# A selective-scan decoder layer: start of the scan in halves, another split of the scan's work between GpSimd, ScalarE, VectorE and TensorE

**Trace summary.** How to read it: one execution, slowest core, us unless ns; L and a number is a source line. 1 busy time by engine, 2 the same in 40 slices (tenths; PEclk the granted TensorE clock), 3 DMA queues, 4 the chain that set the end, 5 groups by cost and what they waited for, 6 DMA issues and landing times.

```text
span 177.9 us, 4272 instructions; the slowest of 8 cores (176.2 to 177.9 us)
## 1 busy us (share of the span) xinstructions
PE 162.9 (92%) x1584; PEld 114.7 (64%) x1584; DVE 126.1 (71%) x274; ACT 110.3 (62%) x267; POOL 68.3 (38%) x108
## 2 busy tenths in 40 slices
PE   7798999497999998899899899999899999999994
PEld 2355376263746664345676467777686989979894
DVE  2593539999999999985569892887028971657362
ACT  2568869999994695202688767595666556215320
POOL 6298167958999968980283000000000000000000
PEclk9999699999999999999999999999999999999999
DMA  3980799722223341056431000000000000000000
GB/s 77 163 224 4 148 300 297 269 85 33 84 100 89 88 116 46 16 106 167 42 89 39 11 13 4 1 4 1 6 4 0 4 3 4 2 14 7 0 0 15
DMA packets 7785, 11.89 MB, mean 67 GB/s; under 512 B 2491, under 2 KB 5077, under 8 KB 7381
## 3 DMA queue, kind: packets, MB, share of 16 engines
q1 hardware_dynamic: 7357, 11.43, 25.4%
q10 hardware_dynamic: 408, 0.20, 0.5%
HBM read 10.46 MB, written 0.16 MB: 60 GB/s over the span
## 4 chain that ended last, share of the span: by engine, by line
PE 49%; issue 9%; ACT 7%; DVE 6%; POOL 4%; POOLq 0%; DVEq 0%; ACTq 0%
PE ps L1921 9%; PE ps L1936 8%; PE ps L1639 5%; PE ps L1842 4%; PE ps L1818 3%; PE ps L1831 3%; ACT hs L971 2%; DVE hs L1155 2%; PE ps L1868 2%; PE ps L1806 1%; POOL wy L646 1%; ACT k_stack L946 1%; PE ps L1880 1%; PE ps L1893 1%; PE ps L1848 1%
## 5 line engine op out<-in xcount | busy, mean ns | idle before, releaser
L1155 DVE TENSOR_TENSOR_SCAN hs<-dA,ps 128x1024 f32<-128x1024 f32 x16 | 36.4, 2278 | 2.2 <-PE ps L1624 2.2
L1639 PE MATMUL ps<-wy,ident 128*128 128x512 f32 x52 | 26.2, 608 | 3.4 <-POOL wy L646 2.1
L841 ACT ACTIVATE dA<-dts,a_neg 128x255 f32<-128x255 f32 x64 | 27.2, 504 | 0.4 <-DVE dts L1140 0.4
L1624 PEld LDWEIGHTS ps<-ident,hs 128*128 128x128 f32 x128 | 14.5, 141 | 8.4 <-issue 4.7
L1283 DVE TENSOR_REDUCE nm<-ps 128x1 f32<-128x384 f32 (+1 forms) x32 | 18.0, 616 | 2.7 <-PE ps L1819 2.7
L1624 PE MATMUL ps<-ident,hs 128*128 128x128 f32 x128 | 16.9, 275 | 2.2 <-ACT hs L829 1.8
L638 POOL TENSOR_TENSOR hs<-uT,bt 128x512 f32<-128x512 f32 x16 | 16.8, 1066 | 5.2 <-DVE uT L1251 5.1
L971 ACT ACTIVATE hs<-ps 128x768 f32<-128x768 f32 (+1 forms) x16 | 14.2, 915 | 5.8 <-PE ps L1834 5.8
L1534 PE MATMUL ps<-busy 128*128 128x512 bf16 x55 | 15.9, 410 | 1.2 <-DVE dA L1113 1.2
L1639 PEld LDWEIGHTS ps<-wy,ident 128*128 128x128 f32 x52 | 8.4, 190 | 12.6 <-POOL wy L646 6.6
L1936 PE MATMUL ps<-w,wy 128*128 128x128 f32 x128 | 16.0, 278 | 0.0
(11 more groups left out here) (269 smaller groups left out, 331.0 us busy)
## 6 DMA issues: line engine op xcount, KB each, us to landing
w<-c_flat SPq DMA_DIRECT2D x16, 256.0 KB, 3.7
w<-in_w SPq DMA_DIRECT2D x1, 2048.0 KB
mats<-in_mats SPq DMA_DIRECT2D x1, 1028.0 KB, 8.1
w<-in_w SPq DMA_DIRECT2D x1, 1024.0 KB
w<-in_w SPq DMA_DIRECT2D x1, 768.0 KB
k_stack<-parts_k SPq DMA_DIRECT2D x6, 64.0 KB
k_stack<-parts_k SPq DMA_DIRECT2D x9, 38.5 KB
x_tok<-in_x SPq DMA_DIRECT2D x2, 128.0 KB, 2.8
```

The lines of the kernel that those rows point to most:

```text
L841: last = nc.scalar.activation(dA[:, order.index((c, p)) % DA_RING, d, n, 1:CH], dts[:, c, d, 1:CH], ACT.Exp, scale=a_neg[:, d, 2 * p + n:2 ...
L1155: scanned.by(nc.vector.tensor_tensor_scan(states, dA[:, k % DA_RING, :, :, :].rearrange("p d n t -> p (d n t)"), driven, 0.0, ALU.mult, AL ...
L1624: last = mm(ps[:, drive_bank(p) + d, at:at + P], scaled(p)[:, t, n, tile(d)], ident[:, :], start=(t == 1 and n == 0), stop=(t == 0 or c == ...
L1639: last = mm(two(ps[:, 5, :]), ident[:, :], wy[:, order.index((c, p)) % W_RING, :, n, :], start=(p == 0 and n == 0), stop=(p == PAIRS - 1 a ...
```

**Old kernel.**

| | us |
|---|---|
| median of 3 runs | 180.36 (180.13 to 195.97) |
| the profiled execution | 180.23 |
| its span, slowest of 8 cores | 177.9 (176.2 to 177.9 over the cores) |
| PE / PEld busy | 162.9 (92%) / 114.7 (64%) |
| DVE busy | 126.1 (71%) |
| ACT busy | 110.3 (62%) |
| POOL busy | 68.3 (38%) |

**Task.**

```python
x = x + mamba(layernorm(x))          # x: 4 batches, 512 tokens, 128 wide; inner width 256, 16 states
x = x + cross_attn(self_attn(layernorm(x)), ctx)   # 16 heads of 8
x = x + moe(layernorm(x))            # top 1 of 8 experts, 128 -> 512 -> 128
# mamba, the part that the change touches:
xin, z = split(x @ W_in);  xc = silu(causal_conv(xin))
dt, Bm, Cm = split(xc @ W_xproj);  dt = softplus(dt @ W_dt + b_dt);  A = -exp(A_log)
h_t = exp(dt_t * A) * h_{t-1} + dt_t * B_t * xc_t      # per channel and state
y_t = sum_states(h_t * C_t) + xc_t * Dp;  out = (y * silu(z)) @ W_out
```

**Patch.** The first step (0, 0) is done in two halves, one for each channel tile d: softplus, dt, u, turning, scaling, drive and scan each work on half a step. ScalarE's load of the silu table stands ahead of `take_last_tap(1)`, silu of z ahead of the copy of the low-rank projection, and VectorE takes over three copies. The second half of x is loaded from ScalarE's queue. The softplus of chunk 1 on ScalarE moves into the loop. GpSimd weighs in 10 steps instead of 9 (chunk 0: one fewer; chunk 1: two more), adds no state in chunk 0, carries two pairs at a time, and leaves the scaling of steps (1, 4) to (1, 7) to ScalarE. Some of its later work is reordered. The fill matmuls are fewer.

```diff
-        POOL_WEIGHS = {(0, 1), (0, 3), (0, 4), (0, 6), (0, 7), (1, 1), (1, 3), (1, 5), (1, 6)}
-        POOL_ADDS = [(0, 0), (0, 2), (0, 5), (1, 0), (1, 2), (1, 4)]
+        POOL_WEIGHS = {(0, 1), (0, 4), (0, 6), (0, 7), (1, 0), (1, 1), (1, 2), (1, 3), (1, 5), (1, 6)}
+        POOL_ADDS = [(1, 0), (1, 2), (1, 4)]
+        ACT_SCALES = {(1, p) for p in range(SCALE_AHEAD, PAIRS)}
...
-            sp.dma_start(x_tok[:, CT:T, :], xt[:, CT:T, :]).then_inc(x_in[1], 16)
...

             def add_second(c, p):
                 pool.wait_ge(weighed.sem, weighed.at((c, p)))
+                for of in {(c, 0), (c, p)} & POOL_WEIGHS:
+                    pool.wait_ge(pool_weighed.sem, pool_weighed.at(of))
                 at = POOL_ADDS.index((c, p))
...
             def carry_state(p):
                 pool.wait_ge(decay0.sem, decay0.at("d0"))
-                pool.wait_ge(scanned.sem, scanned.at((0, p)))
-                carry.by(pool.tensor_tensor(carried[:, p, :, :], first_decay[:, p, :, :], hs[:, p, :, :, CH - 1], ALU.mult), p)
-
-            def first_key_parts():
...
+            scale_first(0)
+            scale_first(1)
+            for s in order[1:SCALE_AHEAD]:
                 scale_turned(*s)
-            CARRY_AT = {(0, 3): (0, 1), (0, 4): (2, 3), (0, 5): (4, 5), (0, 6): (6,), (0, 7): (7,)}
+            CARRY_AT = {(0, 4): 0, (0, 5): 2, (0, 6): 4, (0, 7): 6}
             for s in order:
-                for p in CARRY_AT.get(s, ()):
-                    carry_state(p)
-                if nxt(*s, SCALE_AHEAD):
-                    scale_turned(*nxt(*s, SCALE_AHEAD))
+                if s in CARRY_AT:
+                    carry_state(CARRY_AT[s])
+                if back(*s) in POOL_ADDS[1:]:
+                    add_second(*back(*s))
                 if s in POOL_WEIGHS:
                     weigh_second(*s)
-                elif s in POOL_ADDS and s[1]:
-                    add_second(*s)
-                if s == (0, 1):
-                    second_steps()
-                if s == (0, 7):
-                    picks_k()
-                if s == (1, 3):
-                    attn_xn0()
-                if s == (1, 2):
+                if nxt(*s, SCALE_AHEAD) and nxt(*s, SCALE_AHEAD) not in ACT_SCALES:
+                    scale_turned(*nxt(*s, SCALE_AHEAD))
+                if s == (0, 2):
+                    second_dt()
+                if s == (0, 3):
+                    second_u()
+                if s == (1, 1):
                     settle()
                     by_heads = lambda ap: ap.rearrange("p (e h) -> p h e", h=H)
                     heads_sb.by(pool.tensor_copy(to_heads[:, :].rearrange("p (h e) -> p h e", h=H), by_heads(ident[:, :])), "ident")
                     pool.wait_ge(mats_in, 16)
                     heads_sb.by(pool.tensor_copy(wk1_heads[:, :].rearrange("p (h e) -> p h e", h=H), by_heads(mat("wk1"))), "wk1")
+                if s == (1, 2):
+                    low_rows.by(pool.memset(k_stack[0:64, :, :].bitcast(FP32)[:, :, 0:CH // 2], 0.0), "k")
                 if s == (1, 4):
-                    low_rows.by(pool.memset(k_stack[0:64, :, :].bitcast(FP32)[:, :, 0:CH // 2], 0.0), "k")
+                    attn_xn0()
+                    picks_k()
+                if s == (1, 6):
+                    first_key_rest()
             first_key_parts()
...
         def _(act):
+            act.dma_start(x_tok[:, CT:T, :], x.rearrange("(t p) d -> p t d", p=P)[:, CT:T, :]).then_inc(x_in[1], 16)
...
+                    xp_act.by(nc.scalar.copy(bt[:, c, :, t, :], ps[:, 6, CH + t * N:CH + (t + 1) * N].rearrange("p (a n) -> p a n", n=2)), (c, f"b{t}"))
+
+            def softplus0(d):
+
+                act.wait_ge(dt_ps.sem, dt_ps.at((0, d)))
+                act.wait_ge(dt_sb.sem, dt_sb.at(f"relu{d}"))
+                soft.by(nc.scalar.activation(spa[:, d, :], ps[:, dt_bank(0, d), 0:CH], ACT.Abs, bias=col("bdt")[:, d:d + 1]), (0, "abs", d))
+                act.wait_ge(soft.sem, soft.at((0, "abs", d)))
+                soft.by(nc.scalar.activation(spa[:, d, :], spa[:, d, :], ACT.Exp, scale=-1.0), (0, "exp", d))
+                act.wait_ge(soft.sem, soft.at((0, "exp", d)))
...
                 ut_sb[1].by(nc.scalar.copy(uT[:, 1, :, :].rearrange("p t d -> p (t d)"), ps[:, 7, :]), "ut")

+            def scale_first(d):
+                act.wait_ge(xp_dve.sem, xp_dve.at((0, "b1")))
+                act.wait_ge(ut_sb[0].sem, ut_sb[0].at("ut" if d else "ut0"))
+                for n in range(2):
+                    last = nc.scalar.activation(scaled(0, 0)[:, 1, n, tile(d)], uT[:, 0, 1, tile(d)], ACT.Copy, scale=bt[:, 0, 0, 1, n:n + 1])
...
+                    act.wait_ge(carry.sem, carry.at(p - p % 2))
+                for t in (1, 0) if (c, p) in ACT_SCALES else (1,):
+                    for n in range(2):
+                        last = nc.scalar.activation(scaled(c, p)[:, t, n, :], uT[:, c, t, :], ACT.Copy, scale=bt[:, c, p, t, n:n + 1])
+                scaled_sb[1].by(last, (c, p))
+
+            def decays_first(d):
+                act.wait_ge(dt_sb.sem, dt_sb.at(f"dt{d}"))
                 for n in range(2):
-                    last = nc.scalar.activation(scaled(p)[:, 1, n, :], uT[:, c, 1, :], ACT.Copy, scale=bt[:, c, p, 1, n:n + 1])
-                scaled_sb[1].by(last, (c, p))
+                    last = nc.scalar.activation(dA[:, 0, d, n, 1:CH], dts[:, 0, d, 1:CH], ACT.Exp, scale=a_neg[:, d, n:n + 1])
...
             m_rstd_of(1)
             take_last_tap(0)
             xnt_copy(1)
+            nc.scalar.preload_act_table_set("silu_and_others")
             take_last_tap(1)
-            nc.scalar.preload_act_table_set("silu_and_others")
             silu_x(0)
             act.wait_ge(pre_ps.sem, pre_ps.at(("z", 1)))
+            silu.by(nc.scalar.activation(sz[:, :, :], ps[:, 4:6, :], ACT.Silu), "z")
             xp_copy(0)
-            silu.by(nc.scalar.activation(sz[:, :, :], ps[:, 4:6, :], ACT.Silu), "z")
             silu_x(1)
             nc.scalar.preload_act_table_set("natural_log_exp_and_others")
-            softplus(0)
-            xp_copy(1)
-            b_copy(0)
+            softplus0(0)
+            softplus0(1)
             act.wait_ge(dconst.sem, dconst.at("a_neg"))
-            decays(*order[0])
-            scale_turned(*order[0])
+            decays_first(0)
+            scale_first(0)
+            decays_first(1)
+            scale_first(1)
+            scale_turned(*order[1])
             decays(*order[1])
-            scale_turned(*order[1])
             scale_turned(*order[2])
             decays(*order[2])
             scale_turned(*order[3])
-            softplus(1)
-            relu_steps()
-            b_copy(1)
             for s in order:
                 if nxt(*s, DA_RING):
                     decays(*nxt(*s, DA_RING))
                 if nxt(*s, SCALE_AHEAD):
                     scale_turned(*nxt(*s, SCALE_AHEAD))
+                if s == (0, 0):
+                    softplus1()
+                    relu_steps()
+                if s == (0, 1):
+                    b_copy(1)
                 if s == (0, 2):
                     first_decays()
...
+                dve.wait_ge(soft.sem, soft.at((0, "ln", d)))
+                dve.wait_ge(dt_sb.sem, dt_sb.at("relu1"))
+                dt_sb.by(nc.vector.tensor_tensor(dts[:, 0, d, :], dts[:, 0, d, :], spa[:, d, :], ALU.add), f"dt{d}")
+                dve.wait_ge(dt_sb.sem, dt_sb.at(f"dt{d}"))
+                dve.wait_ge(silu.sem, silu.at(("x", 0, d)))
+                dt_sb.by(nc.vector.scalar_tensor_tensor(out=u[:, 0, d, :], in0=dts[:, 0, d, :], scalar=col("valid"), in1=xc[:, 0, d, :],
+                                                        op0=ALU.mult, op1=ALU.mult), f"u{d}")
+
+            def b_copy0():
+                dve.wait_ge(xp_ps.sem, xp_ps.at((0, "b")))
+                for t in range(CT):
...
+                ut_sb[0].by(nc.vector.tensor_copy(uT[:, 0, :, tile(d)], two(ps[:, turned_bank(d), 0:CH], CT)), "ut" if d else "ut0")
+
+            def scan_first(d):
+                dve.wait_ge(decay.sem, decay.at((0, 0) if d else "d0"))
+                dve.wait_ge(drive_ps.sem, drive_ps.at((0, 0) if d else "d0"))
+                scanned.by(nc.vector.tensor_tensor_scan(hs[:, 0, d, :, :].rearrange("p n t -> p (n t)"), dA[:, 0, d, :, :].rearrange("p n t -> p (n t)"),
+                                                        ps[:, drive_bank(0) + d, :], 0.0, ALU.mult, ALU.add), (0, 0) if d else "d0")

...
                 norm_scale(m_xn, lambda t, c=c: (c, t), x_tok, mmv, mrs, mxn, CT * c)
             convolve(0)
             convolve(1)
+            copy_c_rows(0)
             dve.wait_ge(cols_in, 16)
+            relu0(0)
+            relu0(1)
             dve.wait_ge(a_exp.sem, a_exp.at("a_exp"))
             dconst.by(nc.vector.tensor_scalar(a_neg[:, :, :], a_neg[:, :, :], -1.0, None, ALU.mult), "a_neg")
             for d in range(DT):
```

(155 more changed lines are left out.)

45 lines of the change are left out of this document (24 added, 21 removed).

**Estimate beforehand.** The scan stage was taken to end when VectorE, never idle there, has done its work. From 180.4 us: 4.9 off for the earlier start, 0.3 added, 0.4 off, 0.8 added, giving 176.2 us, range 174.0 to 179.0.

**Effect.** Slower: a run takes 0.8% more time than it did.

The changed kernel takes 181.43 us (median of 4 runs, 181.22 to 181.79), the kernel before 180.25 us beside it. The ratio is 1.008, with a 95% interval of 1.0051 to 1.011: slower by 0.8%, where I had forecast 176.2 us. One of the four executions of the kernel before fell in a slower state of the chip (195.97 us), and the ratio leaves it out.

A forecast was written before the change was run, and what follows sets the result against it.

The forecast's parts named there:

- The stages behind are a chain and should only shift: Stages after the scan stage: claimed to move earlier with it, with no gain or loss of their own counted.
- The head start of 4.9 us: Beginning of scan stage: first two scans and first product done at about 26.7 us instead of 31.6, through halves.
- What work VectorE is given: Scan stage: one of three things said to set its end, beside the first scan's start and another engine falling behind.
- The saving in products (0.4 us): VectorE's products: one in chunk 0 grows from 0.82 to 1.21 us, two in chunk 1 shrink by as much.
- the price of TensorE's added sums (0.8 us): Chunk 0: TensorE sums two more states where it was busy 8.94 of 10 us; 0.8 us taken back.
- my terms (0.3 and 0.8 us lost, 0.4 saved): Scan stage: 0.3 for chunk 1's softplus on ScalarE holding the fifth scan, 0.8 for TensorE's sums, 0.4 saved in products.
- The named way to miss: Chunk 0: TensorE's sums or ScalarE's softplus becomes the limit, helped by lower clock after fewer fills; 3 us back, 179 us.

The follow-up runs named there:

- the new split alone: Kernel before with its old beginning, but new GpSimd sets, ScalarE scaling in chunk 1, two-pair carry, picks_k ahead of attn_xn0: 180.78 us, ratio 1.0028.

**Why the prediction was wrong.**

I forecast 176.2 us (174.0 to 179.0) with 0.6 for faster by over 2%; measured were 181.43 us, slower by 0.8%.

- **"The stages behind are a chain and should only shift" was the step that failed, at the hand-over from the scan to the gate (`yz`, the product with silu of z).** I followed VectorE to its last scan and put down nothing for GpSimd's new order and for what must come between that scan and the gate. Main cause of the outcome: GpSimd now has two pieces of later work, `attn_xn0`, ahead of which it waits 4.1 us for ScalarE, and then `picks_k` (2.0 us), ahead of its products of steps (1, 5) and (1, 6). On the slowest core these come at 74.2 us, on top of VectorE's last three products, which then take 4.51 us instead of 2.70; TensorE has no matmul for 2.1 us, and on four of eight cores its clock falls to 1.2 GHz, which makes the gate wait 3.9 us instead of 2.2. From the last scan to the gate it took 6.80 us before, 8.92 with the change, and 10.62 where the clock fell. With only `picks_k` and `attn_xn0` swapped it took 6.77, and the kernel 178.36 us (ratio 0.9913 to the kernel before, where the change had 1.008). With only the idle time of TensorE filled the kernel took 179.79 us (0.9969), so about 1.1 points of the 1.7 are reached by keeping the clock; the products late and stretched account for the rest.
- **The head start of 4.9 us was mis-sized; it was 1.7 us.** That is the start of the third scan, 30.40 to 28.71 us, medians over the cores. Three parts: I read the start off core 3, whose first scan came at 26.03 us, where the median core's came at 24.87, so 1.2 us were that core's own: VectorE's first instruction on x came 0.7 us later there, and TensorE's clock fell to 0.50 at 18 to 20 us, which only core 0 shared. The first half-scan started at 21.8 us and not at 20.5 to 21. And the halves did not close up: the second half-scan came 2.0 us behind the first, and the product behind it took 1.43 us and not 1.20. In the order of each engine copy, scaling and drive of the second half stand behind those of the first; that this makes the 2.0 us is likely, but no run separates it.
- **"What work VectorE is given" was taken by durations alone.** VectorE multiplies each step's states by C, one state or both. I counted a product of one state for 0.82 us and one of two for 1.21. Undisturbed they are 0.67 and 1.20, and against a GpSimd operation that reads at the same time up to 1.76 and 2.09 (2.33 in the kernel with the new split alone). So a head start can be lost while VectorE is never idle: with the new beginning alone and GpSimd's old split of the work, the third scan was 1.8 us early and the last one 0.2 us, time 180.71 us. With the new split as well, the last scan was 2.6 us early. With the new split in the old beginning, and `picks_k` ahead of `attn_xn0`, the last scan was 0.5 us late, time 180.78 us.
- **The saving in products (0.4 us) and the price of TensorE's added sums (0.8 us) could not be seen by themselves.** TensorE was busy 9.77 of 10 us in the middle of the stage, without holding VectorE up there, so nothing supports the 0.8 us. Between the third and the last scan the change gained 0.9 us (head start 1.7 to 2.6), where my terms (0.3 and 0.8 us lost, 0.4 saved) made a loss of 0.7; what the gain is made of was not measured.
- **The named way to miss** had the low clock after fewer fill matmuls in it, and the clock did fall in the beginning on cores 6 and 7 (0.50 at 22 to 24 us, first half-scan up to 1.0 us later than on the others). That the fewer fill matmuls did it is not shown: before, with more of them, the clock fell in the beginning as well, on cores 0 and 3 (0.50 at 18 to 20 us). The named way to miss also took TensorE or ScalarE for the limit of chunk 0, and neither was: VectorE was busy 10.00 of 10 us there. With seven more fill matmuls in the beginning and GpSimd's order left, the time was 181.15 us; with the swap as well, 178.08 us. The larger loss to the clock was at the end of the stage, where I did not look.

Even repaired, with the two calls swapped and the seven fill matmuls added, the kernel is at 178.08 us, 1.9 us above the forecast. Its third scan is 1.4 us early instead of 4.9. Of these missing 3.5 us the stretch up to the last scan gives 1.3 back, as it gained 0.6 us where I had put a loss of 0.7; that leaves about 2.2 us, which is roughly the distance.

**What to carry to other kernels.**

Follow every engine, not only the full one, through the last steps of a stage: what a side engine has in its order ahead of the last piece that the next stage needs can be on the critical path, however well it fitted earlier in the stage. Where two engines slow each other down, count a shift in time as a new pattern of meetings, and not as a constant gain: each half of this change was worth nothing alone. Take start times as medians over the cores, and look at each core's clock, as the slowest core of one execution carries its own delay.

**What the runs showed of the hardware.**

- VectorE's products and GpSimd's, started at the same time, took about the sum of both. In the changed kernel VectorE's last three products (0.68 us each undisturbed, together 2.04) and GpSimd's two (1.27 each, 2.54) make 4.58 us; VectorE's group took 4.51, and GpSimd's 2.92. The Trainium skill, SBUF — State Buffer, section "Who interferes with whom", says that a VectorE instruction with two SBUF inputs contends with a GpSimd instruction that reads SBUF; the trace agrees. VectorE's scans, which read one operand from PSUM, stayed at 2.26 to 2.29 us, also under GpSimd's products.
- The granted clock fell to 0.50 after TensorE had had no matmul for 2.1 us and no weight load for 2.9 us, on cores 0, 3, 4 and 6 but not on 1, 2, 5 and 7, with the same program and idle time. The step cost 1.7 us (3.91 against 2.21 us of waiting). In the beginning it fell on cores 6 and 7 after idle times of 1.6 us and less, and not on core 1, with the same idle times. The same kernel can thus have another slowest core in each execution.
- VectorE's first instruction on x, which waits for the load of its first half, started at 3.0 us (median of the cores) before and with the new split alone, and at 3.3 to 3.5 us in the six kernels with the new beginning, where the second half of x is loaded from ScalarE's queue. Which of the beginning's edits does this was not tried.
